# A transformer block on one core: gate products, key sums, y and the ternary quantising in a new order

## What was changed

- Loads: the identity matrix comes by a load of its own, behind the small columns; the weights of the gate ga come ahead of the last half of x. 
- Front: two warming products in place of five, then the products of ga with broadcast columns, ahead of the first key products. GpSimd no longer makes -mean*rstd; ScalarE makes it where it needs it.
- Keys: one running sum kv_sum in place of two with a closing addition on GpSimd; the rotation is cut into cos, sin and sum with gate work and sums in between; wa reads its column out of the bank.
- y: each pair's bank is opened by its transposes, and the products follow; the row of gb is spread within the second pair.
- Quantising of w1 and w2 goes by columns (both chunks, 256 or so at a time) and is spread between the x1 sums and the first up units; abs sums and signs of w3 move among the up units, its quantising is in two parts.
- Roundings of the second layer's hm to hm_hi move from VectorE to ScalarE; the hidden parts get twelve buffers instead of three; banks are dealt anew.

```diff
-KEEP_WARM = 5
+KEEP_WARM = 2
-        y_bank = [bank[0], bank[1], bank[6], bank[2]]
-        turn_bank = [[bank[i] for i in (0, 1, 2, 3)], [bank[i] for i in (3, 0, 1, 0)]]
-        up_bank = [(bank[4], bank[5]), (bank[6], bank[7]), (bank[2], bank[3])]
-        down_bank = [bank[i] for i in (0, 1, 4, 5, 6, 7, 2, 3)]
+        y_bank = bank[0:4]
+        turn_bank = [[bank[i] for i in (0, 1, 2, 3)], [bank[i] for i in (6, 1, 2, 3)]]
+        up_bank = [(bank[4], bank[5]), (bank[6], bank[7]), (bank[0], bank[1])]
+        down_bank = [bank[i] for i in (2, 3, 4, 5, 6, 7, 0, 1)]
...
 # ScalarE
+            def high_hm(layer, i):
+                n = layer * PAIRS + i
+                act.wait_ge(hm_ready, KC * (n + 1))
+                nc.scalar.activation(hm_hi[:, :, pair_cols(i)], hm[:, :, pair_cols(i)], ACT.Identity
+                                     ).then_inc(hm_hi_ready, KC)
...
                 if n == 0:
                     norm_apply(1, 2)
-                if n == 3:
-                    modulate(1, 3)
                 if n >= 1:
                     hid_hi_part(n - 1)
-                if n == 1:
+                if n == 2:
                     modulate(1, 2)
+                    high_hm(1, 2)
+                if n == 4:
+                    modulate(1, 3)
+                    high_hm(1, 3)
+                if n == 5:
+                    abs_sums(2)
+                if n == 8:
+                    signs(2)
...
 # VectorE
             dve.wait_ge(a_summed, 1)
-            nc.vector.tensor_copy(a[:, :], bank[6][:, 0:KC]).then_inc(a_ready, 1)
...
             for k in range(KC):
-                nc.vector.scalar_tensor_tensor(wa[:, k, :], w_out[:, k, :], a[:, k:k + 1], rows[:, 0, :],
+                nc.vector.scalar_tensor_tensor(wa[:, k, :], w_out[:, k, :], a_cols[:, k:k + 1], rows[:, 0, :],
                                                ALU.mult, ALU.mult).then_inc(wa_ready, 1)
             q_cos(1)
+            gate_size_of(1, GB)
             q_sin(1)
+            gate_of(1)
+            threshold(0)
             q_sum(1)
-            quantise(0, 0, 1)
-            quantise(0, 1, 2)
...
             add_y(0)
             norm_stats(1, 0)
+            quantise(0, both, slice(0, 2 * P))
+            add_y(1)
+            norm_stats(1, 1)
             threshold(1)
-            add_y(1)
-            quantise(1, 0, 1)
-            norm_stats(1, 1)
-            quantise(1, 1, 2)
-            threshold(2)
+            quantise(1, both, slice(0, REST + 2 * P))
             norm_apply(1, 1)
-            split_hm(1, 0)
+            low_hm(1, 0)
             add_y(2)
-            split_hm(1, 1)
             norm_stats(1, 2)
-            add_y(3)
-            norm_stats(1, 3)
+            low_hm(1, 1)
+            quantise(0, both, slice(2 * P, 4 * P))
+            quantise(1, both, slice(REST + 2 * P, REST + 4 * P))
...
+            product(0)
+            add_y(3)
+            product(1)
+            norm_stats(1, 3)
+            quantise(0, both, slice(4 * P, HID))
+            quantise(1, both, slice(REST + 4 * P, HID))
+            norm_apply(1, 3)
+            product(2)
+            product(3)
+            product(4)
+            low_hm(1, 3)
+            product(5)
+            for n in range(4):
+                hid_lo_part(n)
+            product(6)
+            hid_lo_part(4)
+            product(7)
+            hid_lo_part(5)
+            threshold(2)
+            quantise(2, slice(0, 3), slice(0, D))
+            product(8)
+            quantise(2, slice(3, HC), slice(0, D))
+            product(9)
+            hid_lo_part(6)
+            product(10)
+            hid_lo_part(7)
+            product(11)
+            for n in range(8, len(ORDER)):
+                hid_lo_part(n)
...
 # TensorE
             keep_warm(bank[6], KEEP_WARM)
+            pe.wait_ge(wm_ga_loaded, 16)
+            first_mod_columns(GA)
             kv_first_pair()
-            pe.wait_ge(wm_ga_loaded, 16)
-            pe.wait_ge(mod_a_ready, 2)
-            mod_columns(GA, SB)
             kv_tile(2)
...
+            pe.wait_ge(kv_in_ready, TILES)
+            pe.wait_ge(hg_ready, KC)
+            y_turned(0, 0, 1)
+            pe.wait_ge(q_rot_ready, 1)
+            pe.wait_ge(q_pass_ready, 1)
             pe.wait_ge(wa_ready, KC)
-            pe.wait_ge(hg_ready, KC)
-            y_pair(0, 0, 1)
-            y_pair(1, 0, 1)
-            pe.wait_ge(rows_ready, 2)
+            y_product(0, 0)
+            y_product(0, 1)
+
+            y_turned(1, 0, 1)
+            y_product(1, 0)
             gamma(1)
-            y_pair(2, 0, 1)
-            gamma(2)
+            pe.wait_ge(gate_ready, 2)
+            pe.wait_ge(q_pass_ready, 2)
+            spread(gb_rows, 1).then_inc(rows_spread, 1)
+            y_product(1, 1)
+
+            pe.wait_ge(hg_ready, 2 * KC)
+            pe.wait_ge(q_rot_ready, 2)
+            y_turned(2, 0, 1)
+            y_product(2, 0)
+            y_product(2, 1)
             turn(1, 0)
-            y_pair(3, 0)
-            pe.wait_ge(x1_ready, 1)
+            y_turned(3, 0, 1)
+            y_product(3, 0)
+            pe.wait_ge(x1_ready, 2)
             turn(1, 1)
-            y_pair(3, 1)
+            y_product(3, 1)
...
             def up(n, cs):
                 h, j = ORDER[n]
                 if n >= 3:
                     pe.wait_ge(hid_ready, n - 2)
+                if j < FULL:
+                    pe.wait_ge(quant_ready, 2 * (j // 2 + 1))
+                if n == 1:
+                    pe.wait_ge(thr_ready, 2)
...
-            pe.wait_ge(quant_ready, 2 * KC)
+            first_pair, second_pair = slice(0, 2 * P), slice(2 * P, 4 * P)
...
+            for n in (0, 1):
+                up(n, first_pair)
+            pe.wait_ge(hm_lo_ready, PAIRS + 2)
+            for n in (0, 1):
+                up(n, second_pair).then_inc(up_done, 1)
+            up(2, slice(0, N)).then_inc(up_done, 1)
+            pe.wait_ge(x1_ready, 3)
+            turn(1, 2)
+            up(3, slice(0, N)).then_inc(up_done, 1)
+            up(4, slice(0, N)).then_inc(up_done, 1)
+            pe.wait_ge(x1_ready, 4)
+            turn(1, 3)
+            up(5, slice(0, N)).then_inc(up_done, 1)
+
+            pe.wait_ge(hm_lo_pool_ready, 1)
+            for n in (HC, HC + 1, HC + 2):
+                up(n, first_pair)
+            pe.wait_ge(hm_lo_ready, 2 * PAIRS - 1)
+            for n in (HC, HC + 1, HC + 2):
+                up(n, second_pair).then_inc(up_done, 1)
+            gamma(2)
+            for n in range(HC + 3, len(ORDER)):
+                up(n, slice(0, N)).then_inc(up_done, 1)
```

More of the change, by code:

```diff
@@ L68, in adaln_block @@
         w3 = sb("w3", [P, HC, D])
-        consts = sb("consts", [P, P + 3 * KC])
-        ident, c, bq, bo = (consts[:, a:b] for a, b in ((0, P), (P, P + KC), (P + KC, P + 2 * KC),
-                                                       (P + 2 * KC, P + 3 * KC)))
+        ident = sb("ident", [P, P])
+        feature_cols = sb("feature_cols", [P, 3 * KC])
+        c, bq, bo = (feature_cols[:, i * KC:(i + 1) * KC] for i in range(3))
         ones = sb("ones", [P, P])
@@ L141, in adaln_block @@
         sig = sb("sig", [P, 3, N])
-        hid = sb("hid", [P, 3, N])
+        hid = sb("hid", [P, NH * HC, N])
+        size_c = sb("size_c", [P, HC * D])
         hid_hi = sb("hid_hi", [P, HC, S], F32R)
@@ L277, in norm_apply @@
                 src = (x, x1)[layer]
-                act.wait_ge(norm_ready, layer * PAIRS + i + 1)
+                nth = ACT_NORMS.index((layer, i)) + 1
+                act.wait_ge(neg_mean_ready, nth)
+                act.wait_ge(rstd_ready, layer * PAIRS + i + 1)
+                for t in (2 * i, 2 * i + 1):
+                    nc.scalar.activation(neg_mean_rstd[:, layer, t:t + 1], neg_mean[:, layer, t:t + 1], ACT.Identity,
+                                         scale=rstd[:, layer, t:t + 1]).then_inc(norm_ready, 1)
                 if layer == 1:
                     act.wait_ge(xn_ready, TILES + 2 * i)
+                act.wait_ge(norm_ready, 2 * nth)
                 for t in (2 * i, 2 * i + 1):
@@ L315, in _ @@
                     modulate(0, 3)
+                    high_hm(0, 3)
                 act.wait_ge(kv_done, t + 1)
@@ L329, in _ @@
                     spread_rows(1, bank[3][:, 0:D], 0)
+                    signs(0)
             def q_pass(h):
@@ L340, in q_cross, with gate_norm @@
                                          bias=bq[a0:a0 + HALF, 0:1]).then_inc(q_crossed, 1)
-            def gate_norm(k):
+            def gate_norm(h):
                 act.wait_ge(gate_ready, 1)
                 act.wait_ge(gated_bo_ready, 1)
-                nc.scalar.activation(hm[:, k, :], hm[:, k, :], ACT.Identity, bias=gated_bo[:, k:k + 1],
-                                     scale=rows_src[:, 0, k:k + 1]).then_inc(hg_ready, 1)
+                for k in range(KC):
+                    nc.scalar.activation(hm[:, k, cols(h)], hm[:, k, cols(h)], ACT.Identity, bias=gated_bo[:, k:k + 1],
```

(167 more changed lines are left out.)

142 lines of the change are left out of this document (45 added, 97 removed).

## The program it belongs to

```python
mod = (silu(c) @ wmod).reshape(1, 6, 1, -1)
sa, ca, ga, sb, cb, gb = ...          # ga, gb: sign kept, size at least 0.25
h = layernorm(x) * (1 + ca) + sa
Q, K, V = split(h @ W_in.T + b_in)    # the first half of Q's and K's features is rotated
A = sum_over_tokens(K / max(norm(K), 1e-12) * V)
x = x + ga * ((A * Q) @ W_out.T + b_out + h)
h = layernorm(x) * (1 + cb) + sb
quant(w) = clip(round(w / (mean(abs(w)) + 1e-8)), -1, 1)
x = x + gb * ((sigmoid(h @ quant(w1).T) * (h @ quant(w2).T)) @ quant(w3).T)
```

## The kernel as it stood

| | us |
|---|---|
| median of three runs | 86.43 (86.33 to 87.17) |
| the profiled execution | 87.04 |
| its span | 85.2 |
| TensorE busy | 77.5 (91%) |
| weight loads busy | 65.9 (77%) |
| VectorE busy | 70.5 (83%) |
| ScalarE busy | 51.2 (60%) |
| GpSimd busy | 18.4 (22%) |

### One profiled run, no edit

One profiled execution on the slowest core, in us unless ns is written; L12 is line 12 of the kernel. 1 busy time (PEld: TensorE's weight loads), 2 busy tenths in 40 slices (PEclk: granted clock), 3 DMA queues, 4 the chain that ended last, 5 costly groups with the idle time before them and its releaser, 6 DMA issues. The chain is left out here.

```text
span 85.2 us, 1352 instructions
## 1 busy us (share of the span) xinstructions
PE 77.5 (91%) x439; PEld 65.9 (77%) x439; DVE 70.5 (83%) x185; ACT 51.2 (60%) x96; POOL 18.4 (22%) x34
## 2 busy tenths in 40 slices
PE   3989899999999999989994799999999999999940
PEld 2749576887888887958884599888788878999930
DVE  2044899969999999999999789869999999998560
ACT  0631626969998449999945493989867388400000
POOL 4004070644322082000054402566000000000000
PEclk9999999999999999999999999999999999999999
DMA  0899999999600000000000000000000000003351
GB/s 18 149 360 420 416 399 413 416 407 405 268 4 0 0 0 0 4 0 0 0 8 0 0 0 0 0 0 0 0 0 12 0 0 0 0 0 130 116 185 62
DMA packets 3322, 8.93 MB, mean 105 GB/s; under 512 B 370, under 2 KB 754, under 8 KB 3316
## 3 DMA queue, kind: packets, MB, share of 16 engines
q1 hardware_dynamic: 3168, 8.78, 27.3%
q10 hardware_dynamic: 148, 0.07, 0.4%
HBM read 7.81 MB, written 1.05 MB: 104 GB/s over the span
## 5 line engine op out<-in xcount | busy, mean ns | idle before, releaser
L971 PE MATMUL bank<-hm_hi,w12q 128*128 128x512 f32 (+1 forms) x52 | 14.8, 366 | 0.0
L971 PE MATMUL bank<-hm_lo,w12q 128*128 128x512 f32 (+1 forms) x52 | 14.4, 358 | 0.0
L704 POOL TENSOR_TENSOR rstd<-var_eps,minus_half 128x2 f32<-128x2 f32 x8 | 6.4, 795 | 30.5 <-DVE neg_mean L410 30.5
L271 ACT ACTIVATE hm<-bank,mod,scale 128x256 f32<-128x256 f32 x16 | 8.2, 565 | 4.5 <-PE bank L774 3.6
L1013 PE MATMUL bank<-w3q,hid_hi 128*128 128x256 f32 x48 | 10.7, 283 | 0.0
L971 PEld LDWEIGHTS bank<-hm_lo,w12q 128*128 128x128 f32 x52 | 9.1, 188 | 1.7
L971 PEld LDWEIGHTS bank<-hm_hi,w12q 128*128 128x128 f32 x52 | 9.0, 188 | 1.4
L1020 PE MATMUL bank<-w3q,hid_lo 128*128 128x256 f32 x40 | 9.9, 283 | 0.0
L400 DVE BATCH_NORM_STATS2 stats<-x 128x6 f32<-128x256 f32 x16 | 6.0, 417 | 4.2 <-DMA x<-x_in 4.1
L380 ACT ACTIVATE sig<-bank 128x512 f32<-128x512 f32 (+1 forms) x12 | 7.1, 593 | 3.3 <-PE bank L971 3.3
L373 ACT ACTIVATE hid_hi<-hid 128x512 fp32r<-128x512 f32 (+1 forms) x12 | 7.6, 631 | 2.3 <-DVE hid L660 2.0
(11 more groups left out here) (105 smaller groups left out, 162.2 us busy)
## 6 DMA issues: line engine op xcount, KB each, us to landing
w<-w_in SPq DMA_DIRECT2D x2, 704.0 KB, 9.4
wm<-wm_in SPq DMA_DIRECT2D x3, 256.0 KB, 5.3
wm<-wm_in SPq DMA_DIRECT2D x1, 768.0 KB, 12.0
w<-w_in SPq DMA_DIRECT2D x1, 768.0 KB, 15.1
out<-x SPq DMA_DIRECT2D x3, 256.0 KB, 2.1
x<-x_in SPq DMA_DIRECT2D x2, 256.0 KB, 5.5
w_kv<-w_kv_in SPq DMA_DIRECT2D x1, 512.0 KB, 6.1
x<-x_in SPq DMA_DIRECT2D x1, 512.0 KB, 7.1
```

The lines of the kernel that those rows point to most:

```text
L271: nc.scalar.activation(hm[:, k, pair_cols(i)], turn_bank[layer][i][:, k * 2 * P:(k + 1) * 2 * P], ACT.Identity, bias=mod[:, shift_c, k:k + ...
L704: nc.gpsimd.tensor_tensor(rstd[:, layer, pair], var_eps[:, layer, pair], minus_half[:, :], ALU.pow).then_inc(rstd_ready, 1)
L971: last = nc.tensor.matmul(up_bank[n % 3][m][:, cs], w12q[:, k, c0[m]:c0[m] + P], t[:, k, h * N + cs.start:h * N + cs.stop], start=(i == 0 ...
```

## A guess before measuring

TensorE was taken to set the time, hardly idle from about 14 us to the end; 86.4 less 2.6 for the earlier start plus 1.5 us for waits gives 85.3 us, range 84.0 to 86.9 us.

## Measured

Slower: a run takes 3.0% more time than it did.

| | before | after |
|---|---|---|
| median, us | 86.52 (86.33 to 87.17, 4 runs) | 89.14 (88.88 to 90.21, 4 runs) |
| ratio to before | 1 | 1.0299 (1.0245 to 1.0353) |
| span of the profiled execution | 85.2 | 87.4 |
| TensorE, first up product to first down product | 49.83 to 71.32: 21.49 | 47.18 to 73.16: 25.98 |
| TensorE's last product, start | 81.76 | 83.58 |

The account below looks back on a forecast made before the run.

Parts of the forecast that it names:

- the up products would start 2 to 3 us earlier: Front and y together: work and holes taken from TensorE ahead of the up products start them 2 to 3 us earlier.
- The holes at y: At y: transposes fill TensorE's 0.42 us wait for wa; holes of 1.16 and 0.50 us before two turns mostly close.
- the front: Ahead of the keys: three fewer warming products and the late gate products gone, against eight wide ones; perhaps 0.4 us gained.
- Three places of waits: Among the up products: TensorE waits for w1 and w2's last columns and the sixth and ninth hidden products, 0.5 to 0.8 us each.
- the term given back: Among the up products: moved quantising, one x1 sum and w3's sizes and signs cost 1.0 to 2.3 us in waits.
- one x1 sum: Among the up products: one x1 sum counted as moved there, within the 1.0 to 2.3 us of waits.
- The strongest way to be slower: Up and down products: three waits of 0.8 us each, w3's signs hold the down products another 1 us; end at 87.4 us.

## Review

### Why the prediction was wrong

**The main cause.** The change starts the up products 2.65 us earlier, but it puts the last pair's x1 sum and norm statistics behind the first two hidden products, and the norm, the turn and the modulation that follow on them one unit later. VectorE and ScalarE take their lists in order, so each of these holds the products behind it, and each product holds, through its rounding on ScalarE, the sigmoids behind it. TensorE, which ran through the up units without a hole, now waits there: the stage from the first up to the first down product takes 25.98 us in place of 21.49. With that norm work put ahead again and the last turn ahead of the fifth unit (the third pair's x1 sum and statistics went one step ahead with it), the kernel took 86.93 us in place of 89.14, about the time of the kernel before (ratio 1.0026). With the last pair's part alone put late into a kernel in the old order, 86.92 us became 89.9.

**What was right.** That the up products would start 2 to 3 us earlier: 47.18 in place of 49.83 us. The holes at y closed as forecast (0.42, 1.16 and 0.50 us became 0.29 in all), while the front gave less, which hardly mattered: 0.4 us were forecast, and the first q product starts at 29.32 in place of 29.40 us. Three places of waits were right as well: for the last columns of w1 and w2 at the fifth unit, for the sixth hidden product, and for the ninth, which stands behind w3's signs. A fourth wait, 0.32 us for the second pair's rest at the first two units, was not foreseen.

**The step that failed** is the term given back for the work moved among the up products: "three waits of 0.5 to 0.8 us, in all 1.0 to 2.3 us". It measured 4.5 us.

- The wait for the sixth hidden product lasted 1.69 us. The prediction named its place but priced the moved work as "one x1 sum" and counted nothing for the last pair's statistics, norm, turn and modulation, which go later with it. Their chain makes the wait: the norm took VectorE 1.72 us (0.74 in the trace before), ScalarE stood 1.70 us on the third hidden product, and sigmoid, modulation, rounding, rest and product (59.41 to 63.58 us) followed one by one.
- Each wait costs more than its idle time. Idle, the four make 2.71 us; by the starts of the products they cost 3.75 us, since TensorE also runs out of work ahead of a wait and starts more slowly behind it.
- Another 0.6 us is w3's sum over partitions (0.52 us) with its restart. The prediction left it out; before, it stood just ahead of the hole of 1.16 us at the turn. With it the up stage is accounted for to about 0.1 us. The 24 more products of the new order are narrower, with the same number of columns in all, and cost nothing that shows.
- VectorE finishes the hidden parts 4.0 us later (the last one starts at 77.94, not 73.94), so the outputs' scaling starts later and runs without a pause, and the end comes 0.3 us further behind TensorE's last product.

With the measured terms the sum holds between the two traces: a span of 85.2 us less 2.65 plus 4.49 plus 0.32 gives 87.4 us, which is the span after. The strongest way to be slower that the prediction named had the right sign but stopped at 87.4 us, since it priced each wait at 0.8 us; its own terms, 86.4 less 2.6 plus 2.4 plus 1.0, give 87.2.

**What does not explain it.** ScalarE's work for w3: moved earlier, the time was 88.46 us and the wait of 1.69 us was still there. The quantising: put ahead of the up units, 88.34 us, with a wait of 1.36 us left. Each is worth 0.7 to 0.8 us; with the 2.2 us of the norm work that is more than the 2.6 us lost, so the parts do not simply add, which fits their lying on one chain. Nor is VectorE short of time: it was busy 3.92 of the 6 us from 58 to 64 us, where it was busy 5.93 before. The roundings moved to ScalarE and the later hidden parts were not put back alone; with both left as changed, the norm work alone brought back 2.2 us.

**Where the gain went, as far as it was shown.** With the order of before from the second norm on, front, keys and y as changed start the up products only 1.2 us earlier, so much of the early start comes from work pushed behind it; the up stage is then 1.04 us longer, 0.6 of it w3's sum among the units, and the time is that of before (86.92 us, ratio 1.0014). With the norm work ahead but the quantising and w3's work left among the units, the start stays at 47.26 us, and the up stage is still 1.9 us longer than before: 0.8 at the eighth unit, 0.5 at the last, 0.6 for w3's sum. Moving w3's sizes and signs earlier took the wait at the last unit away; the two were not tried together.

### What to carry to other kernels

An earlier start is a gain only if the work that was put behind it does not stand between the start and its consumers: on engines that work in order, ask of each moved piece which products and releases now queue behind it, and add the links up along the whole loop, with what each wait costs beside its idle time. A busy share of 98% (64 to 74 us before) did not mean that VectorE was the limit, and one of 65% (58 to 64 us after) did not mean that work could be put into its list for nothing: what counts is whether its results come in the order in which TensorE needs them. To find what a part of a change costs, take it out of the new kernel and put it alone into the old order: here that gave 2.2 and 3.0 us, by the same chain but not by the same last link.

### What the runs showed of the hardware

- TensorE's clock fell behind a wait. With the last pair late in the old order, TensorE stood idle 2.32 us, ran for about 0.6 us at full clock, and was then granted 0.51, the 1.2 GHz level, from 63.9 to 67.2 us: products of 512 columns started 0.43 us apart, and not 0.23. Three of six executions were 1.6 us longer, with a mean granted clock of 0.981 in place of 1.00. In the changed kernel's trace no such fall followed the wait of 1.69 us.
- A wait costs TensorE more than the idle time that the profile shows. The idle 1.69 us cost 1.95 us by the starts of the products, and the idle 0.20 us cost 0.47 us.
- VectorE and GpSimd slow one another. The norm of one pair took VectorE 1.72 us while GpSimd worked on a 128x512 subtraction (56.77 to 58.09 us), and 0.73 us when it did not. The other way round, with front, keys and y as changed and the old order behind them, GpSimd's power of 128x2 took 2.13 us when a quantising of 1408 columns had started 0.11 us before it, and 0.69 us when it started first, at 44.12 us, with a quantising of 704 columns behind it. The Trainium skill, page "SBUF — State Buffer", section "Who interferes with whom", says that the two share one pair of ports as an exclusive lock; the trace agrees with its 1.72 against 0.73 us.

```profile
40.55 1.68 DVE L540 SCALAR_TENSOR_TENSOR w12q<-size_a,thr,w 128x1408 fp32r<-128x1408 f32 x1
40.66 2.13 POOL L741 TENSOR_TENSOR rstd<-var_eps,minus_half 128x2 f32<-128x2 f32 x1 [9.03 <-DVE var_eps L422]
```

- The front's first 16 modulation products took 3.78 and 3.79 us in two traces, 2.05 in the others with the changed front and 2.43 in the trace of the kernel before, with TensorE busy throughout and a granted clock of 1.00 in the records; why was not tried.
